# Attention inside a large layer: the product with V turned round, with V in column halves of the array

**Profile.** One profiled execution on the slowest core, in us unless ns is written; L12 is line 12 of the kernel. 1 busy time (PEld: TensorE's weight loads), 2 busy tenths in 40 slices (PEclk: granted clock), 3 DMA queues, 4 the chain that ended last, 5 costly groups with the idle time before them and its releaser, 6 DMA issues.

```text
span 3012.1 us, 91213 instructions; the slowest of 8 cores (2965.1 to 3012.1 us)
## 1 busy us (share of the span) xinstructions
PE 2869.3 (95%) x38146; PEld 1798.1 (60%) x38146; DVE 660.6 (22%) x1137; ACT 2116.3 (70%) x2318; POOL 627.1 (21%) x651
## 2 busy tenths in 40 slices
PE   5899999999999999999999998999999999999998
PEld 3555554555555555555555555444778777877876
DVE  6773111111111111111111111255411111111111
ACT  5889999999999999999999999999111111111111
POOL 3770000010010001100000001023433333333332
PEclk9999999999999999999999999999999999999999
DMA  8776555666756766665675564122375477367530
GB/s 240 245 216 200 200 99 129 165 139 140 162 130 152 154 146 151 146 164 126 141 155 113 129 154 151 40 71 85 104 206 123 107 197 204 76 161 203 168 71 9
DMA packets 136393, 434.85 MB, mean 144 GB/s; under 512 B 77056, under 2 KB 77264, under 8 KB 103744
## 3 DMA queue, kind: packets, MB, share of 16 engines
q0 software_dynamic: 67888, 264.64, 38.8%
q1 hardware_dynamic: 68112, 164.38, 18.2%
HBM read 852.55 MB, written 169.66 MB: 339 GB/s over the span
## 4 chain that ended last, share of the span: by engine, by line
PE 81%; ACT 9%; DMA 6%; issue 3%; DVE 1%; POOL 0%; SPq 0%; another core or an unknown queue 0%; POOLq 0%; ACTq 0%; DVEq 0%
PE psB L920 20%; PE psA L902 19%; PE psA L1045 16%; ACT pt L1106 9%; PE psK L839 7%; PE psV L848 6%; PE psB L1078 4%; DMA ringd<-wsc,widx 4%; PE psK L1078 2%; PE psV L1078 2%; PE psK L843 2%; DMA ringu<-wsc,widx 1%; PE psK L848 1%; PE psK L992 1%; DMA xst<-x 1%
## 5 line engine op out<-in xcount | busy, mean ns | idle before, releaser
L1106 ACT ACTIVATE pt<-psA 128x1024 bf16<-128x1024 f32 x2048 | 1924.5, 1047 | 82.9 <-PE psA L902 59.4
L920 PEld LDWEIGHTS psB<-vx,pt 128*128 128x128 bf16 x16384 | 611.7, 98 | 467.8 <-issue 467.7
L920 PE MATMUL psB<-vx,pt 128*128 128x65 bf16 x16384 | 854.7, 195 | 11.4 <-issue 9.7
L902 PE MATMUL psA<-qt,kt 64*128 64x512 bf16 x4096 | 802.9, 387 | 32.1 <-ACT pt L1106 27.7
L1045 PE MATMUL psA<-xtb,ringu 128*128 128x128 bf16 x9984 | 584.9, 221 | 23.6 <-DMA ringu<-wsc,widx 20.7
L1045 PEld LDWEIGHTS psA<-xtb,ringu 128*128 128x128 bf16 x9984 | 575.7, 99 | 42.3 <-issue 25.4
L902 PEld LDWEIGHTS psA<-qt,kt 64*128 64x128 bf16 x4096 | 203.6, 92 | 461.6 <-issue 377.0
L1146 ACT ACTIVATE silb<-psA 128x512 f32<-128x512 f32 x156 | 93.2, 597 | 490.6 <-PE psA L1045 486.2
L839 PE MATMUL psK<-xnTs,wqkv 128*128 128x512 bf16 x1024 | 358.0, 383 | 2.9 <-issue 1.7
L848 PE MATMUL psV<-wqkv,xnTs 128*128 128x128 bf16 x3584 | 326.3, 219 | 2.7 <-issue 2.7
L738 POOL DMA_INDIRECT ringu<-wsc,widx x156 | 158.5, 1016 | 345.4 <-PE psA L1045 323.9
(11 more groups left out here) (187 smaller groups left out, 1422.9 us busy)
## 6 DMA issues: line engine op xcount, KB each, us to landing
xnTs<-xnT SPq DMA_DIRECT2D x91, 1024.0 KB
wsc<-gate_up POOLq DMA_DIRECT2D x64, 1024.0 KB, 9.7
xst<-x SPq DMA_DIRECT2D x64, 512.0 KB, 8.1
wsc<-down POOLq DMA_DIRECT2D x32, 1024.0 KB, 9.6
xnT<-xnTs SPq DMA_DIRECT2D x16, 1024.0 KB, 9.7
xs<-zero POOLq DMA_DIRECT2D x13, 792.0 KB, 6.2
xre<-x SPq DMA_DIRECT2D x16, 512.0 KB
out<-outst POOLq DMA_DIRECT2D x16, 512.0 KB, 3.0
```

The source lines that it names most:

```text
L902: mm = E.matmul(psA[:, o:o + 512], kt[p % 2][hh * 64:hh * 64 + 64, kc * 128:(kc + 1) * 128], qt_[p % 2][hh * 64:hh * 64 + 64, qb * 512:(qb ...
L920: mm = E.matmul(psB[:, hh * 512 + j * 65:hh * 512 + j * 65 + 65], pt[:, po:po + 128], vx[p % 2][:, vo:vo + 65], start=(group_start(g) and ...
L1106: E.activation(pt[:, (g % 4) * 1024:(g % 4 + 1) * 1024], psA[:, (g % 2) * 1024:(g % 2 + 1) * 1024], AF.Exp, bias=EXP_BIAS, scale=0.125).th ...
```

**Timings so far.**

- median of 3 runs: 3040.56 us
- the profiled execution: 3013.64 us
- span of its slowest core: 3012.1 us (cores: 2965.1 to 3012.1)
- TensorE matmuls busy: 2869.3 us (95%), 38146 of them
- TensorE weight loads busy: 1798.1 us (60%)
- ScalarE busy: 2116.3 us (70%)
- VectorE busy: 660.6 us (22%)
- the product with V (L920) on the chain that ended last: 20% of the span
- the scores (L902) on that chain: 19%
- the exponentials (L1106) on that chain: 9%

**Task.**

```python
xn = _layernorm(x, axis=-1)                                  # x: (2, 8192, 1024)
x = x + attn(xn, ...) + ffn(xn, ...)

def attn(x, ...):                                            # 16 heads of 64
    q, k, v = x @ Wq + bq, x @ Wk + bk, x @ Wv + bv
    attn = softmax(q @ k.T / 8, axis=-1)
    y = x + (attn @ v) @ Wo + bo
    return (y - mean(y)) * rsqrt(var(y) + 0.001) * gamma + beta

def ffn(x, ...):
    probs = softmax(x @ gate_w);  top 2 of 8, made to sum to 1
    hidden = silu(x @ gate_e) * (x @ up_e)                   # width 2048
    return sum over the two experts of prob * (hidden @ down_e)
```

**Modification.** In the product with V, V is now the weight: 64 columns for each of the two heads, one head in each column half of the array, and the exponentials stream, 512 columns a head. The context arises turned, with the 2 x 64 head dimensions on the partitions and the 512 queries along the row, as the output projection wants it; the transposes and the copies after them are gone. The column of ones in V is gone too. The sums come from matmuls of their own: in every second step four matmuls with 32 columns of ones, in four column quarters of the array, stream the exponentials of two steps and two heads again. VectorE adds the halves of the even and odd steps, exchanging partitions, takes the reciprocal and multiplies, in seven parts spread over the steps; the last block does it at once. Of the first expert block's 64 groups of gate and up matmuls, 20 and not 12 are issued right after the last block of attention.

The core of the diff:

```diff
-PE_TAIL = tail_events([(("tr", 0), 0), (("tr", 1), 2)] + [(("wo", i), 4 + i * 11 // 18) for i in range(18)])
+PE_TAIL = tail_events([(("wo", i), 4 + i * 11 // 18) for i in range(18)])
...
+def finish_events():
+
+    parts = [("swap", 0, 1), ("swap", 1, 2), ("add", 0, 3)] + [("tile", i, 5 + 2 * i) for i in range(4)]
...
-FIRST_FILL, FILL_STEPS = 12, 64
+FIRST_FILL, FILL_STEPS = 20, 64
...
+            def key_sums(g):
+
+                if g == 1:
+                    E.wait_ge(v_one, 1)
+                if group_start(g - 1) and g > 1:
+                    E.wait_ge(v_dn, group_of(g))
+                for gg in (g - 1, g):
+                    for hh in range(2):
+                        j = 2 * hh + gg % 2
+                        po = (gg % 4) * 1024 + hh * 512
+                        mm = E.matmul(psB[32 * j:32 * j + 32, 512:1024], ones32[:], pt[:, po:po + 512],
+                                      start=group_start(g - 1), stop=group_end(g), tile_position=(0, 32 * j))
+                return mm
+
             def times_v(g):
...
                 for hh in range(2):
-                    for j in range(4):
-                        po = (g % 4) * 1024 + hh * 512 + j * 128
-                        vo = (kc * 2 + hh) * 65
-                        mm = E.matmul(psB[:, hh * 512 + j * 65:hh * 512 + j * 65 + 65], pt[:, po:po + 128],
-                                      vx[p % 2][:, vo:vo + 65], start=(group_start(g) and j == 0),
-                                      stop=(group_end(g) and j == 3))
+                    po = (g % 4) * 1024 + hh * 512
+                    vo = (kc * 2 + hh) * 64
+                    mm = E.matmul(psB[hh * 64:hh * 64 + 64, 0:512], vx[p % 2][:, vo:vo + 64], pt[:, po:po + 512],
+                                  start=group_start(g), stop=group_end(g), tile_position=(0, hh * 64))
+                if g % 2:
+                    mm = key_sums(g)
                 mm.then_inc(t_pv, 1)
...
-                    for c in range(4):
-                        cc = half * 4 + c
-                        mm = E.matmul(ps[:, c * 128:(c + 1) * 128],
-                                      ctxb[:, t * D + cc * 128:t * D + (cc + 1) * 128], idn[:],
-                                      start=(c == 0), stop=(c == 3))
-                    mm.then_inc(t_ca, 1)
-                    return
...
-                    E.matmul(ps[:], ctxt[:, (t % 2) * D + c * 128:(t % 2) * D + (c + 1) * 128],
+                    E.matmul(ps[:], ctxb[:, t * D + c * 128:t * D + (c + 1) * 128],
                              wob[:, c * D + half * 512:c * D + half * 512 + 512], start=(c == 0), stop=False)
...
+            def take_block(n):
+
+                co = (n % 2) * 512
+                E.wait_ge(v_ct, 4 * (n - 1))
+                E.wait_ge(t_pv, KC * (n + 1))
+                E.tensor_copy(cx[:, co:co + 512], psB[:, 0:512]).then_inc(v_cx, 1)
+                E.tensor_copy(dn[:, co:co + 512], psB[:, 512:1024]).then_inc(v_dn, 1)
+
+            def finish_block(what, n, i):
...
+                    lo, hi = 64 * i, 64 * i + 32
+                    E.tensor_copy(rden[lo:lo + 32, :], dn[hi:hi + 32, co:co + 512])
+                    E.tensor_copy(rden[hi:hi + 32, :], dn[lo:lo + 32, co:co + 512]).then_inc(v_sw, 1)
...
+                    E.tensor_tensor(out=rden[:], in0=rden[:], in1=dn[:, co:co + 512], op=ALU.add).then_inc(v_su, 1)
...
+                    E.reciprocal(rden[:, q], rden[:, q]).then_inc(v_rd, 1)
+                    E.wait_ge(v_rd, 4 * n + i + 1)
...
+                    E.tensor_tensor(out=ctxb[:, t * D + p * 128:t * D + (p + 1) * 128],
+                                    in0=cx[:, co + i * 128:co + (i + 1) * 128], in1=rden[:, q],
+                                    op=ALU.mult).then_inc(v_ct, 1)
...
-                if what == "ev":
-                    E.wait_ge(t_ca, 2 * t + half + 1)
-                    E.tensor_copy(ctxt[:, i * D + half * 512:i * D + half * 512 + 512], ps[:]).then_inc(v_ca, 1)
-                elif what == "xn":
+                if what == "xn":
```

More of the change, by code:

```diff
@@ L212, in tail_events @@
     return at
-PE_TAIL = tail_events([(("tr", 0), 0), (("tr", 1), 2)] + [(("wo", i), 4 + i * 11 // 18) for i in range(18)])
-DVE_TAIL = tail_events([(("ev", 0), 1), (("ev", 1), 3), (("xn", 0), 5), (("y", 0), 9), (("y", 1), 15),
+PE_TAIL = tail_events([(("wo", i), 4 + i * 11 // 18) for i in range(18)])
+DVE_TAIL = tail_events([(("xn", 0), 5), (("y", 0), 9), (("y", 1), 15),
                         (("norm", 0), 19), (("out", 0), 25)])
-ACT_TAIL = tail_events([(("ev", 0), 1), (("ev", 1), 3), (("xn", 0), 5)])
-FIRST_FILL, FILL_STEPS = 12, 64
+ACT_TAIL = tail_events([(("xn", 0), 5)])
+def finish_events():
+    parts = [("swap", 0, 1), ("swap", 1, 2), ("add", 0, 3)] + [("tile", i, 5 + 2 * i) for i in range(4)]
+    at = {}
+    for n in range(NP * NQB - 1):
+        start = A_STEPS + 32 + 16 * n if n < 2 else A_STEPS + KC * (n - 1) + 1
+        for what, i, off in parts:
+            at.setdefault(start + off, []).append((what, n, i))
+    return at
+FINISH = finish_events()
+FIRST_FILL, FILL_STEPS = 20, 64
 def fill_units(v):
@@ L319, in build_program @@
         rstd2 = sb("rstd2", 2, F32)
-        rden = sb("rden", 8, F32)
+        ones32 = sb("ones32", 32, BF16)
         idxa = sb("idxa", TQ, I32)
@@ L326, in build_program @@
         slot_row = sb("slot_row", NBK, I32)
-        arena = en(nc.sbuf_tensor("arena", [128, 201024], U8))
+        arena = en(nc.sbuf_tensor("arena", [128, 203072], U8))
         abase = nc.lookup_mls(arena).memorylocations[0].addr
@@ L336, in build_program @@
         kt = [at("kt0", S, BF16, 82240), at("kt1", S, BF16, 0)]
-        vx = [at("vx0", KC * 130, BF16, 98624), at("vx1", KC * 130, BF16, 16384)]
+        vx = [at("vx0", KC * 128, BF16, 98624), at("vx1", KC * 128, BF16, 16384)]
         qt_ = [at("qt0", Q, BF16, 115264), at("qt1", Q, BF16, 33024)]
         pt = at("pt", 4 * 1024, BF16, 37120)
-        cx = at("cx", 2 * 520, F32, 45312)
+        cx = at("cx", 2 * 512, F32, 45312)
+        dn = at("dn", 2 * 512, F32, 196928)
+        rden = at("rden", 512, F32, 201024)
         ctxb = at("ctxb", TQ * D, BF16, 49472)
@@ L386, in build_program @@
         betr = at("betr", D, F32, 176448)
-        ctxt = at("ctxt", 2 * D, BF16, 196928)
         xtb = at("xtb", 3 * DC * BT, BF16, 49472)
@@ L434, in build_program @@
         t_pv = sem("t_pv")
-        t_ca = sem("t_ca")
         t_wa = sem("t_wa")
@@ L441, in build_program @@
         a_exp = sem("a_exp")
-        a_ca = sem("a_ca")
         a_xf = sem("a_xf")
@@ L468, in build_program @@
         v_ro = sem("v_ro")
+        v_one = sem("v_one")
         v_cx = sem("v_cx")
+        v_dn = sem("v_dn")
+        v_sw = sem("v_sw")
+        v_su = sem("v_su")
         v_rd = sem("v_rd")
         v_ct = sem("v_ct")
-        v_ca = sem("v_ca")
         v_xf = sem("v_xf")
@@ L504, in v_chunk @@
         def v_chunk(p, c):
-            return vx[p % 2][:].rearrange("p (k h o) -> p k h o", k=KC, h=2)[:, 4 * c:4 * c + 4, :, 0:64]
+            return vx[p % 2][:].rearrange("p (k h o) -> p k h o", k=KC, h=2)[:, 4 * c:4 * c + 4, :, :]
         def piece(pc):
@@ L586, in prog_sync @@
                     for b in range(3):
-                        E.wait_ge(t_ca, 2 * (b + 1))
+                        E.wait_ge(t_wa, 2 * (b + 1))
                         load_block(b)
@@ L965, in early_tile @@
             def early_tile(t, what, i):
-                half = i if what == "tr" else i // 9
+                half = i // 9
                 ps = psK if half == 0 else psV
[L969 to L974, removed]
+                if i == 0:
+                    E.wait_ge(d_wo_, 48)
+                    E.wait_ge(v_ct, (NP - 1) * TQ + t + 1)
+                if i % 9 == 0:
                     if t:
                         E.wait_ge(v_ya, 2 * t - 1 + half)
-                    for c in range(4):
-                        cc = half * 4 + c
-                        mm = E.matmul(ps[:, c * 128:(c + 1) * 128],
-                                      ctxb[:, t * D + cc * 128:t * D + (cc + 1) * 128], idn[:],
-                                      start=(c == 0), stop=(c == 3))
-                    mm.then_inc(t_ca, 1)
-                    return
[L984 to L987, removed]
+                    elif half == 0:
+                        E.wait_ge(v_k, gen_a(NP * NCH - 1, 0) + 1)
                     else:
-                        E.wait_ge(a_ca, 2 * (t - NE) + 2)
+                        E.wait_ge(v_v, NP * NCH)
                 if i % 9 < 8:
                     c = i % 9
-                    E.matmul(ps[:], ctxt[:, (t % 2) * D + c * 128:(t % 2) * D + (c + 1) * 128],
+                    E.matmul(ps[:], ctxb[:, t * D + c * 128:t * D + (c + 1) * 128],
                              wob[:, c * D + half * 512:c * D + half * 512 + 512], start=(c == 0), stop=False)
@@ L1068, in prog_tensor @@
                         E.wait_ge(v_cx, NP * NQB + A_GROUPS - 2)
```

(83 more changed lines are left out.)

**Forecast.** ScalarE's exponentials were the floor, TensorE nearly tied. Shape changes gave +90 to +360 us, first steps and last pass some +30, transposes 5 to 10 back; likeliest +260, so 3290 us, 8 in 10 between 3080 and 3480.

**Effect.** Change in run time: +14.9%.

| | before | after |
|---|---|---|
| median | 3008.78 us (10 runs) | 3459.87 us (10 runs) |
| ratio | | 1.149, 95% interval 1.1443 to 1.1537 |
| the profiled execution, span | 3012.1 us | 3452.4 us |
| TensorE busy | 2869.3 us (95%) | 3343.6 us (97%) |
| ScalarE idle ahead of an exponential | 82.9 us | 392.0 us |

The kernel became 15% slower. In some executions of each kernel the cores of one die or of both show a lower granted clock and take longer: the medians are of all executions, the ratios and the two single times of the last experiment leave those out. The page after: first the slices, then the groups that answer to the earlier trace rows, with the two new ones.

A forecast was written before the change was run, and what follows sets the result against it.

The forecast's parts named there:

- the limit before: Steps with projections: ScalarE and TensorE nearly tied, ScalarE a floor, TensorE with about 0.02 us to spare in 1792 steps.
- What the change removes: Product with V: the old one was already near its stream, 8 x 65 columns in 0.25 us.
- The prices of the new groups: TensorE: turned product 0.32 us, sums 0.16 us a step if quarters overlap; 0.25 becomes 0.48, +0.23 us a step.
- the discount on changes of shape: Likeliest loss put at +260 us, between +90 and +360 us for cheap and full-price changes of the array's shape.
- the case that every change costs its 0.11 us: 1792 steps with projections: every change of array shape costs 0.11 us, about +0.20 us a step, +360 us.
- the other end: Changes between column shapes and the full array cost little: 0.05 us a step, about +90 us.
- The first steps and the last pass: The first 128 steps and the last pass together add some 30 us.
- The transposes given back: Context transposes and copies go, 8 matmuls and 2 copies a tile, mostly under ScalarE's floor: 5 to 10 us back.
- the longer finish of the last block: End of the last attention block: costs a few us, filled with expert work.
- The floor of ScalarE: ScalarE's 2048 exponentials, about 0.92 us a step, set a floor that the change doesn't touch.

The follow-up runs named there:

- the last experiment: Changed kernel with the turned product in the full array, all 128 columns of V as weights, and no sums: 3337.81 and 3347.65 us.

**Why the prediction was right in its direction and low in its size.**

The prediction was 3290 us, 8 in 10 between 3080 and 3480, with +260 us as the likeliest loss. Measured are 3459.87 us and +451, inside the range and near its upper end. Some luck is in that: 3290 less 260 is 3030 us for the kernel before, and ten runs of it have a median of 3008.78, so the starting point hid 21 us of the miss.

**What was said of the limit before: right.** It read TensorE and ScalarE as nearly tied, TensorE with about 0.02 us a step to spare. In the quiet stretch there was one exponential in 0.923 us with both engines over 99% busy. Over the 1664 steps with projections that follow the first 128, TensorE was idle for 18.7 us of 1584.3, 0.01 us a step, and ScalarE for 33.0. So only 0.01 to 0.02 us a step of what the change added was hidden, and 0.237 us a step was left.

**What the change removes: right.** The old product streamed 8 x 65 = 520 columns in 0.25 us. Turned, it streams 512 columns of each head in two column halves at once. Hardly any column was saved, and having 8320 matmul instructions less bought nothing.

**The prices of the new groups: nearly right, each a little low.** The prediction took 0.32 us for the product with V and 0.32 us for the sums in every second step, from the 0.32 us of the scores, which already ran in two row halves. The trace after has 0.34 and 0.33: 0.02 us a step short for the product and 0.005 for the sums, about 40 us over 1664 steps.

**The step that failed: the discount on changes of shape.** The sum for the case that every change costs its 0.11 us was +360 us, the other end, with changes between the column shapes and the full array nearly free, +90 us, and the likeliest was put at +260 us, as if part of them were free. None is. No row of the kernel before had a change to or from a column shape, and the two changes that a step did have, row halves to the full array and back, both showed their 0.11. With 30 us for the first steps and the last pass, and 5 to 10 back, the full price adds up to some 380 us; the discount took about 120 of them off (an estimate from the prediction's own terms), the largest part of the 191 us by which +260 missed +451. Three kernels made from the changed one show the price:

- With the projections grouped in pairs, the same matmuls with one change of shape less in two steps, the kernel took 3371.18 us in place of 3459.87: over 1664 steps that is 0.104 us a change.
- With the sums' matmuls in V's own column halves, V's product ahead of them took 0.24 us where it had taken 0.34, and the kernel 3352.0 us.
- With the turned product in the full array and no sums, its two streams took 0.44 us, with no change behind them, and the kernel 3337.81 and 3347.65 us. In column halves, with a change behind and the sums left out too, the product took 0.34 us, and the kernel 3165.14. One stream of 0.21 us less for one change more saved 0.10 us, so the change took 0.11.

**The main cause, in one sum.** In two steps the array changed its shape 4 times before (scores, full array, scores, full array) and 7 times after (row halves, column halves, full; row halves, column halves, column quarters, full). Three more changes at 0.104 to 0.11 us are 0.31 to 0.33 us in two steps, 0.16 a step. The sums' stream of 512 columns, 0.21 us in two steps (0.32 less a change), is 0.11 a step. The old product took 0.25 us for a stream of about 0.22 (520 columns at the 0.21 of 512), so about 0.03 goes: 0.16 + 0.11 - 0.03 = 0.24 us of TensorE's time. Read from the starts alone, the product with V took 0.25 us a step before, and it takes (0.34 + 0.34 + 0.33) / 2, about 0.50, with its sums after, +0.25. The waits that TensorE had before hid 0.01 to 0.02 of it, and the pace changed by 0.237. The larger part of the loss is therefore in changing the shape, the smaller in streaming the exponentials a second time for the sums. Divided the other way, by what is left out: with the sums left out the kernel took 3165.14 us, still 1.0487 times the kernel before (1.0439 to 1.0535). In the 1664 steps the sums cost 266 us (1978.8 to 1713.1), and the turned product 129 us (1713.1 against 1584.3).

The Trainium skill, "TensorEngine Tiling (Array Packing)", Key Properties under Tiling Modes, says "Mode switching requires drain". These runs agree that every change costs time, 0.10 to 0.11 us; that a drain is what the time goes to, they don't show. The Trainium skill, "TensorE: Matmul & The Clock Gate", Part 2, has the drain of the array as about 128 cycles; at 2.4 GHz that is an estimate of 0.05 us, about half of what is measured, and the measurement decides.

**The first steps and the last pass: too small.** The prediction gave them 30 us together; they cost 15 and 46. The last pass's 192 steps with the output projection lost 24 us to the sums (210.6 us without them, 234.8 with them); the other 22 us remain without the sums; the turned product and waits for VectorE are in them, and they were not told apart. The rows of the changed kernel's timeline, TensorE's matmuls at the end of a block in the last pass:

```profile
2387.31 0.39 PE L918 MATMUL psA<-qt,kt 64*128 64x512 bf16 x2
2387.63 0.41 PE L949 MATMUL psB<-pt,vx 128*64 128x512 bf16 x2
2391.89 1.01 PE L1011 MATMUL psK<-wob,ctxb 128*128 128x512 bf16 x2 [3.85 <-DVE ctxb L1526]
2392.84 0.61 PE L918 MATMUL psA<-qt,kt 64*128 64x512 bf16 x2
2393.38 0.64 PE L949 MATMUL psB<-pt,vx 128*64 128x512 bf16 x2
```

The output projection waits 3.85 us for VectorE, which now takes a reciprocal and a product for every tile. It does so after two of the blocks, 7.7 us in all.

**The transposes given back: not seen.** 5 to 10 us were expected from the transposes and copies that went. From the last exponential to the end the time is 909.9 us before and 911.8 after, so nothing shows there, and neither does the longer finish of the last block, which the prediction put at a few us under expert work; the two were not measured apart. In the last pass the saving from the transposes, if any, is hidden under the +46; it was not measured alone.

**The floor of ScalarE: right.** In the first 64 steps of the last pass, where TensorE has neither projections nor output tiles, ScalarE sets the pace at 0.92 us a step, and the same change costs nothing: 58.6 and 58.7 us for the 64 steps.

**What to carry to other kernels.**

Count two things before turning a product round to get fewer and longer matmuls: the columns that stream, and how often the array changes between full, row tiles and column tiles in a step. Here each change costs as much as half of a 512-column stream, so groups of one shape belong together; turning the product into column tiles, which saved next to no streamed columns, and moving the sums out of its stream into one of their own both lost here. And where two engines are tied to within 0.02 us a step, take every price at its full measured value, because there is nothing for it to hide under.

**What the runs showed of the hardware.**

- Column halves and quarters overlap almost fully: with a change of shape behind them two matmuls with 512 columns take 0.34 us and four take 0.33 us from the group's start to the next, as the scores' two row halves take 0.32. With no change behind them the two halves take 0.24 us, and 512 columns in the full array 0.22 to 0.23.
- The price of a change of shape is nearly the same for every pair of shapes seen: a group of 512 columns takes 0.32 to 0.34 us from column halves to quarters or to the full array, 0.33 from quarters to the full array or to row halves, 0.32 from row halves to column halves or to the full array and 0.31 to 0.33 from the full array to row halves, against 0.22 to 0.24 with no change (column halves to column halves, and full to full).
- Weight loads of 64 columns are no shorter than those of 128: 106 and 98 ns mean. They were hidden under matmuls: in the 1664 steps the changed kernel's TensorE had no idle time.
- After the wait of 3.85 us for VectorE TensorE ran at its lower clock for a few microseconds: from 2391.90 to 2396.40 us the granted clock is 0.50, the 1.2 GHz level, and the scores' pair took 0.54 us to the next start and not 0.32. The groups from 2391.89 to 2396.98 us took 5.1 us; by their times elsewhere in the pass (0.53 for two matmuls of the output projection, 0.32 for scores, 0.34 and 0.33 for the product and the sums) they would have taken about 3.0, an estimate. The wait thus cost some 2 us more than its length.
